# Attention over edges: score minus maximum on TensorE through identity matmuls, score matmul over 128 rows

## The edit

Before, one VectorE operation subtracted the maxima of a piece. Now TensorE forms the difference in PSUM, two columns at a time (the first group one), by a matmul with the identity and one with the negated identity that accumulates; ScalarE takes the exponential from PSUM, seven times per piece. The scores have six banks and the differences two. TensorE issues the first six score matmuls of the next piece ahead of the differences and the rest behind them. `efTs` and `Wcat` grow from 17 to 128 rows, the added 111 filled with zeros once ahead of the stage, and the four loads of `Wcat` come after that fill.

```diff
--- before.py
+++ after.py
@@ -108,6 +108,14 @@
     return k // 2
 
 
+def two(g):
+
+    return (J3 - 1, 1) if g == 0 else (J3 - 1 - 2 * g, 2)
+
+
+TWOS = (J3 + 1) // 2
+
+
 def third_of(k):
 
     return k // R3
@@ -146,6 +154,7 @@
         notstart = sb("notstart", [P, COLS])
         weight = sb("weight", [P, COLS])
         ident = sb("ident", [P, P])
+        neg_ident = sb("neg_ident", [P, P])
         last_edge = sb("last_edge", [NP, NT], I32)
         has = sb("has", [NP, NT])
         deg = sb("deg", [NP, NT])
@@ -273,8 +282,8 @@
         peak = {s: carve(P, J3, CC) for s in (0, 2, 1)}
         LAST = (N3 - 1) % R3
         xrows = [carve(P, J3 * 16) for _ in range(R3)]
-        efTs = [carve(17, J3 * P) for _ in range(R3)]
-        Wcat = carve(17, 2, CC)
+        efTs = [carve(P, J3 * P) for _ in range(R3)]
+        Wcat = carve(P, 2, CC)
         flag_all = carve(P, 2, COLS)
         flag3 = [carve(P, 2, J3) for _ in range(R3)]
         drop = carve(P, CC); decay = carve(P, CC)
@@ -342,7 +351,7 @@
         index3_loaded = [sem(f"index3_loaded{s}") for s in range(R3)]
         wa_ready = sem("wa_ready"); scored = sem("scored")
         flags3_made = sem("flags3_made"); peaked = sem("peaked"); leveled = sem("leveled")
-        risen = sem("risen"); dropped = sem("dropped")
+        diff_made = sem("diff_made"); dropped = sem("dropped")
         risen_exp = sem("risen_exp"); decay_exp = sem("decay_exp")
         weighted_msg = sem("weighted_msg"); carry_scaled = sem("carry_scaled"); carry_added = sem("carry_added")
         sums_made = sem("sums_made")
@@ -542,11 +551,11 @@
 
             sp.wait_ge(table_ready, 9)
             sp.dma_start(table16.rearrange("(p t) c -> p t c", t=NT), X[:, :, :]).then_inc(table_written, 16)
+            sp.wait_ge(ready3, 1)
             for half_, (w, b) in enumerate(((Wa, ba), (Wm, bm))):
                 sp.dma_start(Wcat[0:16, half_, :], w).then_inc(Wcat_loaded, 16)
                 sp.dma_start(Wcat[16:17, half_, :], b.rearrange("(a n) -> a n", a=1)).then_inc(Wcat_loaded, 16)
 
-            sp.wait_ge(ready3, 1)
             src3 = src.rearrange("p (k u) -> p k u", u=J3)
             ef3 = efT.rearrange("c (k n) -> c k n", k=N3)
             index3 = index[:, :, :].rearrange("p s (h u) -> p (s h) u", u=J3)
@@ -567,7 +576,7 @@
                 sp.dma_start(index3[:, s, :], src3[:, k, :]).then_inc(index3_loaded[s], 16)
                 if before:
                     sp.wait_ge(wa_ready, k * J3 - (R3 - 1) * J3)
-                sp.dma_start(efTs[s], ef3[:, k, :]).then_inc(ef_loaded[s], 16)
+                sp.dma_start(efTs[s][0:17, :], ef3[:, k, :]).then_inc(ef_loaded[s], 16)
                 if before:
                     store3(k - R3, s)
 
@@ -801,8 +810,11 @@
 
             def exps3(k, s):
 
-                act.wait_ge(risen, k + 1)
-                nc.scalar.activation(vals[s][:, :, 0:CC], vals[s][:, :, 0:CC], ACT.Exp).then_inc(risen_exp, 1)
+                for g in range(TWOS):
+                    u0, n = two(g)
+                    act.wait_ge(diff_made, k * TWOS + (g + 1))
+                    nc.scalar.activation(vals[s][:, u0:u0 + n, 0:CC],
+                                         ps[:, 6 + g % 2, 0:n * CC].rearrange("p (u c) -> p u c", u=n), ACT.Exp).then_inc(risen_exp, 1)
                 act.wait_ge(dropped, k + 1)
                 if not known(k) or k >= 1:
                     act.wait_ge(carry_scaled, k)
@@ -997,18 +1009,42 @@
 
             pe.wait_ge(Wcat_loaded, 64)
             pe.wait_ge(tail_ready, 1)
-            RING = 8
-
-            def body3(k, s):
-                pe.wait_ge(ef_loaded[s], third_of(k) * 16 + 16)
-                for u in range(J3):
-
-                    back_ = RING if u >= RING else (J3 - RING if u < J3 - RING else J3)
+            RING = 6
+
+            def scores3(k, s, us):
+                for u in us:
+
+                    back_ = RING if u >= RING else (1 if u == 0 else J3 - RING)
                     if not known(k) or k * J3 + u - back_ >= 0:
                         pe.wait_ge(scored, k * J3 + (u - back_ + 1))
                     nc.tensor.matmul(ps[:, u % RING, :], efTs[s][:, u * P:(u + 1) * P],
                                      Wcat.rearrange("p a b -> p (a b)"), start=True, stop=True).then_inc(wa_ready, 1)
 
+            def diffs3(k, s):
+                for g in range(TWOS):
+                    u0, n = two(g)
+                    if g == 0:
+                        pe.wait_ge(peaked, k * J3 + J3)
+                    else:
+                        pe.wait_ge(leveled, k * (J3 - 1) + 2 * g)
+                    if not known(k) or k * TWOS + g >= 2:
+                        pe.wait_ge(risen_exp, k * TWOS + max(g - 1, 0))
+                    to = ps[:, 6 + g % 2, 0:n * CC].rearrange("p (u c) -> p u c", u=n)
+                    nc.tensor.matmul(to, ident[:, :], vals[s][:, u0:u0 + n, 0:CC], start=True, stop=False)
+                    nc.tensor.matmul(to, neg_ident[:, :], peak[s][:, u0:u0 + n, :], start=False, stop=True).then_inc(diff_made, 1)
+
+            def body3(k, s):
+                more = not known(k) or k + 1 < N3
+                s1 = (s + 1) % R3
+                if more:
+                    pe.wait_ge(ef_loaded[s1], third_of(k + 1) * 16 + 16 if s1 or known(k) else third_of(k) * 16 + 32)
+                    scores3(k + 1, s1, range(RING))
+                diffs3(k, s)
+                if more:
+                    scores3(k + 1, s1, range(RING, J3))
+
+            pe.wait_ge(ef_loaded[0], 16)
+            scores3(0, 0, range(J3))
             over_chunks3(pe, body3)
 
             pe.wait_ge(sums_made, N3 * (J3 - 1))
@@ -1088,6 +1124,7 @@
             v.tensor_copy(srci, idxf).then_inc(relidx_made, 1)
 
             step(v.tensor_copy(want, want_i))
+            step(v.tensor_scalar(neg_ident[:, :], ident[:, :], -1.0, None, ALU.mult))
             dve.wait_ge(pre_pe, 1)
             step(v.tensor_copy(rowno_f, ps[0:NP, 6, 0:NT + 1]))
             v.tensor_copy(rowno, rowno_f).then_inc(rowno_made, 1)
@@ -1456,6 +1493,9 @@
                 step(v.tensor_tensor(tmp[:, :, 0:16], a, X[:, :, :], ALU.add))
                 layernorm(tmp[:, :, 0:16])
 
+            for s in range(R3):
+                step(v.memset(efTs[s], 0.0))
+            step(v.memset(Wcat, 0.0))
             step(v.memset(vals[R3 - 1][:, J3 - 1, :], 0.0))
             step(v.memset(peak[R3 - 1][:, J3 - 1, :], 0.0))
             step(v.tensor_copy(flag_all[:, 0, :], notstart[:, :]))
@@ -1470,7 +1510,7 @@
 
                 dve.wait_ge(wa_ready, k * J3 + (u + 1))
                 v.tensor_tensor(vals[s][:, u, :].rearrange("p (a i o) -> p a i o", a=2, i=16),
-                                ps[:, u % 8, :].rearrange("p (a i o) -> p a i o", a=2, i=16),
+                                ps[:, u % 6, :].rearrange("p (a i o) -> p a i o", a=2, i=16),
                                 xrows[s][:, u * 16:(u + 1) * 16].unsqueeze(1).unsqueeze(3).broadcast_to([P, 2, 16, 16]),
                                 ALU.mult).then_inc(scored, 1)
 
@@ -1515,7 +1555,6 @@
             def fall(k, s):
 
                 dve.wait_ge(leveled, k * UP + UP)
-                v.tensor_tensor(vals[s][:, :, 0:CC], vals[s][:, :, 0:CC], peak[s], ALU.subtract).then_inc(risen, 1)
                 if not known(k) or k >= 1:
                     dve.wait_ge(decay_exp, k)
                 v.scalar_tensor_tensor(out=drop, in0=peak[(s - 1) % R3][:, UP, :], scalar=flag3[s][:, 1, 0:1],
@@ -1523,7 +1562,7 @@
 
             def weigh(k, s):
 
-                dve.wait_ge(risen_exp, k + 1)
+                dve.wait_ge(risen_exp, k * TWOS + TWOS)
                 v.tensor_tensor(vals[s][:, :, CC:2 * CC], vals[s][:, :, CC:2 * CC], vals[s][:, :, 0:CC], ALU.mult)\
                     .then_inc(weighted_msg, 1)
                 dve.wait_ge(decay_exp, k + 1)
```

## The computation

```python
w_m = (efeat @ W_msg + b_msg).reshape(E, in_f, -1)     # E x 16 x 16
w_a = (efeat @ W_attn + b_attn).reshape(E, in_f, -1)
h_src = feat[src][:, :, None]
e1 = w_m * h_src
e2 = w_a * h_src
seg_max = jax.ops.segment_max(e2, dst, num_segments=N)
ex = jnp.exp(e2 - seg_max[dst])
denom = jax.ops.segment_sum(ex, dst, num_segments=N)
attn = ex / denom[dst]
ft = jax.ops.segment_sum(e1 * attn, dst, num_segments=N)
return ft.sum(axis=1)
```

## Baseline

| What | Value |
|---|---|
| Time, median of 3 | 9578.03 us (9576.97 to 9582.11) |
| Profiled execution | 9578.93 us, span 9576.6 us |
| 8500 to 9200 us (700 us of the stage): VectorE busy | 694.44 us |
| the same, TensorE / GpSimd / ScalarE busy | 452.56 / 528.21 / 70.19 us |
| the same, granted TensorE clock, share of full speed | 0.50 |
| First score on VectorE, last exponential of a piece | 7266.92 us, 9423.99 us |
| A fill of 128x512 on VectorE just ahead of the stage | 0.48 us |

### Profiler output for the unedited kernel

How to read it: one execution, slowest core, us unless ns; L and a number is a source line. 1 busy time by engine, 2 the same in 40 slices (tenths; PEclk the granted TensorE clock), 3 DMA queues, 4 the chain that set the end, 5 groups by cost and what they waited for, 6 DMA issues and landing times.

```text
span 9576.6 us, 114661 instructions
## 1 busy us (share of the span) xinstructions
PE 5453.0 (57%) x38164; PEld 3461.7 (36%) x38164; DVE 6361.6 (66%) x9384; ACT 2013.1 (21%) x2489; POOL 6621.4 (69%) x6147
## 2 busy tenths in 40 slices
PE   0797775999799799889940000100005666666661
PEld 0465775666566566656630000100002222222220
DVE  5542764999699699889931111110006999999998
ACT  0464001444344344344410000000000111100110
POOL 1575776776677577677737777577777777777772
PEclk9998887999899899999965555555555555555555
DMA  3353222333233233233311111111112444333442
GB/s 115 111 157 103 54 53 51 90 99 96 73 99 101 68 98 99 79 90 99 101 35 25 25 23 25 21 13 14 13 13 81 156 156 156 150 148 148 156 156 109
DMA packets 379722, 828.11 MB, mean 86 GB/s; under 512 B 185985, under 2 KB 303512, under 8 KB 342477
## 3 DMA queue, kind: packets, MB, share of 16 engines
q1 hardware_dynamic: 180521, 698.11, 19.9%
q0 software_dynamic: 194608, 75.50, 7.1%
q10 hardware_dynamic: 4464, 52.82, 1.3%
HBM read 370.93 MB, written 454.82 MB: 86 GB/s over the span
## 4 chain that ended last, share of the span: by engine, by line
issue 35%; DVE 29%; POOL 29%; DMA 4%; PE 2%; DVEq 1%; SPq 0%; ACT 0%; POOLq 0%
POOL arena L629 26%; DVE arena L1336 6%; DVE arena L1483 4%; DVE arena L1512 4%; DVE arena L1329 3%; POOL arena L642 2%; DVE arena L1527 2%; DVE arena L1503 1%; DVE arena L1360 1%; DVE arena L1268 1%; DVE arena L1275 1%; DVE arena L1472 1%; DMA arena<-dst_rows,arena 1%; DMA arena<-table,index 1%; DVE arena L1537 0%
## 5 line engine op out<-in xcount | busy, mean ns | idle before, releaser
L629 POOL DMA_INDIRECT arena<-table,index x3100 | 3031.7, 978 | 1201.7 <-issue 876.1
L629 POOL DMA_INDIRECT arena<-rel,index x1612 | 1623.9, 1007 | 609.9 <-issue 475.9
L1009 PE MATMUL ps<-arena 17*128 17x512 f32 x1612 | 1398.2, 1062 | 792.5 <-DVE arena L1472 744.0
L929 PE MATMUL ps<-kW3s,arena 128*128 128x256 f32 x6448 | 1835.5, 407 | 0.0
L661 POOL DMA_INDIRECT arena<-table,index x806 | 1572.0, 1950 | 287.8 <-issue 243.9
L1336 DVE TENSOR_REDUCE arena<-arena 128x32 f32<-128x512 f32 x1612 | 1611.1, 1005 | 0.0
L890 PE MATMUL ps<-arena 128*128 128x80 bf16 (+1 forms) x26040 | 1412.1, 213 | 259.3 <-DVE arena L1268 147.4
L890 PEld LDWEIGHTS ps<-arena 128*128 128x128 bf16 x26040 | 1316.0, 102 | 453.0 <-DVE arena L1268 153.2
L1351 DVE TENSOR_TENSOR arena<-arena,weight 128x832 f32<-128x832 f32 (+1 forms) x62 | 84.8, 1368 | 1961.8 <-DMA arena<-rel,index 1961.8
L912 PE MATMUL ps<-arena 128*125 128x16 f32 (+1 forms) x400 | 94.9, 401 | 2230.2 <-DVE arena L1369 2204.8
L929 PEld LDWEIGHTS ps<-kW3s,arena 128*128 128x128 f32 x6448 | 1099.7, 190 | 452.5 <-issue 367.8
(11 more groups left out here) (272 smaller groups left out, 4832.2 us busy)
## 6 DMA issues: line engine op xcount, KB each, us to landing
arena<-h_dram SPq DMA_DIRECT2D x124, 1664.0 KB
sum_rows<-arena SPq DMA_DIRECT2D x62, 3328.0 KB, 10.1
peak_rows<-arena SPq DMA_DIRECT2D x62, 1664.0 KB, 16.7
arena<-table,index POOLq DMA_INDIRECT x3906, 3.5
h_dram<-arena ACTq DMA_DIRECT2D x31, 1664.0 KB
sums<-arena SPq DMA_DIRECT2D x186, 208.0 KB
arena<-pick_index SPq DMA_DIRECT2D x124, 256.0 KB
sums<-arena SPq DMA_DIRECT2D x62, 416.0 KB
```

The lines of the kernel that those rows point to most:

```text
L629: nc.gpsimd.indirect_dma_start(r[:, u * C:(u + 1) * C], None, tables[st], bass.IndirectOffsetOnAxis(index[:, s, u:u + 1], 0))\
L929: m = nc.tensor.matmul(ps[:, b, j * CC:(j + 1) * CC], h2s[s][:, (2 * i + j) * P:(2 * i + j + 1) * P], kW3s[:, :], start=False, stop=(j == ...
L1009: nc.tensor.matmul(ps[:, u % RING, :], efTs[s][:, u * P:(u + 1) * P], Wcat.rearrange("p a b -> p (a b)"), start=True, stop=True).then_inc( ...
```

## A guess before measuring

The prediction took VectorE to bound the kernel: 9578 us less 219 for the subtraction, plus 11 for fills, loads, dependent steps and the last piece, gives 9370 us, range 9350 to 9415.

## Measured

Change in run time: +1.7%.

The changed kernel took 9738.36 us (median of 4, 9735.77 to 9740.44) beside 9577.93 us for the kernel before: ratio 1.0167, 95% interval 1.0149 to 1.0184. The prediction was 9370 us.

A forecast was written before the change was run, and what follows sets the result against it.

The forecast's parts named there:

- VectorE bounds the kernel, and the subtraction holds it 3.54 us per piece: Stage of 62 pieces: VectorE sets the pace at 34.92 us each; removing its subtraction saves 219 us in all.
- the forecast 31.4: VectorE's time per piece, in us, for the work left after the subtraction moves to TensorE.
- ScalarE has seven small exponentials in time for the weighing: ScalarE, per piece: seven exponentials replace one of 2977 ns, take 4.5 to 5 us, ready for the weighing 13 us later.
- The last group of differences ends some 2 us into the next piece: TensorE at the piece boundary: six banks of scores already wait then; score 6 is asked for after about 6 us.
- TensorE needs 22.6 us per piece: TensorE, scores plus differences: 13 x 0.87 x 2 = 22.6 us of the 31.4 us per piece, weight loads hidden.
- Should the clock rise, it only adds slack: TensorE's clock in the stage, then at 0.50: a rise would only add slack; zero rows add no columns.
- The start of the stage, forecast at 6 to 7 us for fills and loads: Added at the stage's start: four fills, about 5 us, and four small loads, 1 to 2 us.
- The late loads, put at 1 to 2 us: Four small loads ahead of the first index load at the stage's start, adding 1 to 2 us.
- The rival of the prediction, weight loads not hidden between the two identities: TensorE's alternating identity matmuls: exposed loads make 36.5 us per piece, kernel about 9680 us; chance of slower 0.05.

## Afterwards

### Why the prediction was wrong

The main cause of the measured 9738 us (before 9578, predicted 9370) is the order of instructions on ScalarE. The exponentials of the differences free the two PSUM banks into which TensorE writes them. On ScalarE they stand behind a copy of segment flags (128x26, 0.2 us) for a later piece, and that copy waits until VectorE has finished the running sums, the end of its round. ScalarE stood there 25.1 us per round in the changed kernel. TensorE formed two of seven groups of differences, waited 8.25 us for a bank, then ran the other five groups and only behind them the last seven score matmuls; VectorE, out of scores after six, waited 5.9 us per round (264.6 us in 45), and a round took 37.5 us in place of 34.9. With nothing changed but that copy moved behind the next piece's exponentials, the kernel took 9379.79 us, 359 us less, and from 8500 to 9200 us VectorE no longer waited for scores. In the changed kernel itself, the last round, where no flags are left to copy and nothing stands ahead of the exponentials of its differences, took 31.39 us. The Trainium skill, page "TensorE: Matmul & The Clock Gate", section "Architectural detail: the array is 16× 32×32, not 1× 128×128", says that ScalarE's and VectorE's queues are strictly first in, first out; by that rule no exponential can pass the copy, and the trace agrees: the first one starts 0.13 us after it (8237.44 after 8237.31 us).

Point by point:

- **"VectorE bounds the kernel, and the subtraction holds it 3.54 us per piece": right.** With the copy moved, most rounds of VectorE took 31.45 us and the mean of 61 was 31.64 ((9224.53 - 7294.57) / 61), as against the forecast 31.4, and VectorE was busy 691.73 of 700 us. In the changed kernel the same saving is there: a round of 37.66 us less 6.09 us of waits (5.74 and 0.35) leaves 31.6. The wait of about 6.1 us outweighs the 3.5 saved.
- **"ScalarE has seven small exponentials in time for the weighing": this step failed.** I added up their durations (estimated at 4.5 to 5 us, measured 4.0: (163.2 + 16.7) / 45) and compared them with the weighing, and for that they were in time: the last began at 8211.32 us, the weighing at 8219.73. I left out that TensorE now waits for them too, far earlier, and what stands ahead of them on ScalarE. The trace of the kernel before showed it: ScalarE waited up to 27.7 us per piece at the flag copy. It did no harm there: the copy ran at 8229.80 us, and the input of the one exponential behind it, VectorE's subtraction, was started only at 8230.10.
- **"The last group of differences ends some 2 us into the next piece": wrong for the same reason.** Five groups were left at that point. From 8200.51 us, when the first bank came free, the first score matmul behind them started at 8211.12 us, 10.6 us later; the six ready scores last VectorE some 6 us. With the copy moved the step held: the matmuls behind the differences began 1.5 us after VectorE's first score of the piece (8216.89 - 8215.42).
- **"TensorE needs 22.6 us per piece": a term sized at half.** One float32 score matmul is two matmul instructions in the trace (1612 of them for 62 x 13 = 806 scores). 22.55 us for 26 instructions was the work of 13 scores; I took each of the 26 for a whole score and so counted half. At the clock of before, scores and differences would need 2 x 22.6 = 45 us (an estimate), more than a round. The Trainium skill, page "FP8 and Floating Point Precision", section "TensorE Precision Notes", gives true float32 four passes through the array; by that, 4 x 512 columns at 2.4 GHz are an estimated 0.85 us per score, and the trace agrees with 0.86 us, two instructions 0.43 us apart.
- **"Should the clock rise, it only adds slack": wrong.** By the 45 us above, the rise is what makes the work fit; no run kept the clock at 0.50 with the differences on TensorE, as they raise it themselves. With the copy moved, the same kernel with scores over 17 rows took 9455.51 us, TensorE busy 683 of 700 us at a granted clock of 0.70; over 128 rows it took 9379.79 us, at 0.91. In the changed kernel as it stands the zero rows are worth 9838.04 - 9738.36 = 100 us.
- **The start of the stage, forecast at 6 to 7 us for fills and loads: about right.** The four fills delay the stage by 6.0 us (7254.59 - 7248.59), where 5 was forecast, and the first score comes 12.5 us later than before. 6.2 of these were lost ahead of the fills, and they are scatter between executions: four kernels with the same instructions up to there reached the fills anywhere from 7234.40 to 7248.59 us. The late loads, put at 1 to 2 us, did not show: VectorE's wait for the first gathered features was 22.07 us before and after. The kernel before with fills, late loads and 128 rows took 9583.3 us beside 9576.33, ratio 0.9997 to 1.0016, which is not told from no change.
- **The rival of the prediction, weight loads not hidden between the two identities (36.5 us per piece on TensorE, 9680 us), did not occur.** Difference matmuls start 0.43 us apart at the high clock, with a load of 0.19 us inside that time. That the measured 9738 us lies near its figure is chance: the kernel was slower by another way.

The sum of the changed kernel: from VectorE's operation that closes the round of the first piece to that of the last, 61 rounds took 2283.25 us (9582.92 - 7299.67), where they took 2130.26 (9421.00 - 7290.74), which is 153 us more. The first of these operations came 8.9 us later than before (7299.67 - 7290.74): the 12.5 us at the first score less the 3.5 us of the first piece's subtraction. Together that is 162 us, the difference of the two profiled spans (9738.4 - 9576.6), beside the 160.4 us of the medians.

### What to carry to other kernels

When work moves to another engine, write down, for each engine on the new chain, the instruction that stands just ahead in its order and what that one waits for. A wait that is free while nothing behind it is ready can stop the whole loop once something is (here 25.1 us at a copy of 0.2 us); such housekeeping belongs behind the work that others wait for. And compare the number of instructions in the trace with the number of matmuls in the code before multiplying a duration by either.

### What the runs showed of the hardware that was not expected

- The number of contracted rows moved TensorE's granted clock, with columns and data otherwise alike: in the kernel before, 17 rows stayed at 0.50 (1.2 GHz) for the whole stage though TensorE was busy 65% of it; with 111 rows of zeros added the stage's mean was 0.71 in spite of longer idle times (up to 19.7 us in place of 12.4), so part of it ran at 2.4 GHz. With the differences on TensorE and scores over 17 rows, TensorE was busy without a break from 8597 to 8606 us over 17 rows at 0.50 and from 8611 to 8619 us over 128 rows at 1.00. The Trainium skill, page "TensorE: Matmul & The Clock Gate", section "What's actually happening", says that the throttled state is the default and that activity releases it. The traces show both levels, but between the kernel before and the same kernel over 128 rows it is the less busy one that was the higher clocked (291.66 us of 700 at 0.71 against 452.56 us at 0.50).
- The clock fell around TensorE's idle time and came back within the next burst: in the changed kernel it was 1.00 from 8218.9 to 8224.0 us, 0.50 from 8230.0 to 8237.8, when TensorE stood idle, and in the burst after the idle time before it (8.67 us) it was 0.51 from 8200.5 to 8204.5 us and 1.00 from 8204.7 to 8210.0. With the copy moved and scores over 17 rows it fell with TensorE hardly idle: 0.88 from 8620 to 8625 us, 0.50 from 8626 to 8640 us, with TensorE busy 13.22 of these 14 us. The difference matmuls came 0.86 us apart at first (two in 1.71 us, 8204.09 - 8202.38) and 0.43 us apart from 8205.11 us on. The first six took 4.60 us (8205.11 - 8200.51) in place of 6 x 0.43 = 2.58 us; by that an estimated 2 us of VectorE's wait of 5.7 us are the clock's.
